# Local features placed from SBUF to SBUF, weights turned beforehand, preparation fused into the first feed-forward stage

### What does this kernel compute?

```python
x = x + 0.5 * _L0_ffn_ref(_layernorm(x), w1, b1, w2, b2)      # binary weights, gelu
x = x + _L0_attn_ref(_layernorm(x), ...)                      # local windows + latents
x = x + 0.5 * _L0_ffn_ref(_layernorm(x), w1, b1, w2, b2)
x = x + 0.5 * _L1_ffn_ref(_layernorm(x), weight, gamma, beta) # ternary weights
x = x + _L1_attn_ref(_layernorm(x), ...)                      # relative positions
x = x + 0.5 * _L1_ffn_ref(_layernorm(x), weight, gamma, beta)

# _L0_ffn_ref: w1 (1024, 256), w2 (256, 1024)
bw = mean(abs(w), axis=1, keepdims=True) * sign(w)
out = gelu(x @ bw1.T + b1) @ bw2.T + b2

# _L0_attn_ref: 16 heads of 16 features
Q, K, V = x @ wq, x @ wk, x @ wv            # window of 64 keys back, blocks of 64
GQ = x @ wgq                                # 8 latent heads of 16
GK, GV = pool16(x @ wgk), pool16(x @ wgv)   # 64 latents
out = (sigmoid(gate_l(Q)) * local(Q, K, V) + sigmoid(gate_r(Q)) * (remote(GQ, GK, GV) @ r_out_w)) @ w_out
```

### Which lines change?

Weights reach the kernel in the layout that the program wants (turned, ordered by row of the tables, padded), so nothing turns them on the chip. The preparation is no stage any more: its loads, moments, signs and magnitudes stand in the first feed-forward stage. In the local attention the columns of wq, wk and wgq are ordered so that each projected block can be copied by one DMA for each part from its 128 partitions to 16 (or 32) partitions of Qp, Kp or GQ4. The jobs of the projection and the order of transfers change; the latent queries are waited for by half. In the second feed-forward stage and the first ternary layer, the transposes of the relative attention's weights are gone, the splits of these weights by GpSimd stand earlier, and the mean of the ternary weights is summed by a matmul.

```diff
-def prep_phase(nc, G, A, L):
...
 def ffn_phase(nc, G, r, beside=None, A=None):
...
+            if r == 0:
+                rows = A["x"].rearrange("b (t p) d -> p (b t) d", p=P)
+                w1 = A["w1t"].rearrange("(k p) h -> p k h", p=P)
+                w2 = A["w2t"].rearrange("(m p) d -> p m d", p=P)
+                sp.dma_start(G.x[:, 0:CT, :], rows[:, 0:CT, :]).then_inc(s["x_in0"], 16)
+                sp.dma_start(G.w1t[:, :, 0:HID // 2], w1[:, :, 0:HID // 2]).then_inc(s["w1_in0"], 16)
+                sp.dma_start(G.x[:, CT:NT, :], rows[:, CT:NT, :]).then_inc(s["x_in1"], 16)
+                sp.dma_start(G.w1t[:, :, HID // 2:HID], w1[:, :, HID // 2:HID]).then_inc(s["w1_in1"], 16)
+                sp.dma_start(G.b1[:, :], A["b1"]).then_inc(s["b1_in"], 16)
+                for half in range(2):
+                    these = slice(half * MH // 2, (half + 1) * MH // 2)
+                    sp.dma_start(G.w2t[:, these, :], w2[:, these, :]).then_inc(s[f"w2_in{half}"], 16)
...
+                    beside.gpsimd_early(pool, G)
...
+                    pool.wait_ge(s["hlo"], MH - 2)
                 beside.gpsimd(pool, G)
...
+            def signs1(half):
+                cols = slice(half * HID // 2, (half + 1) * HID // 2)
+                act.wait_ge(s[f"w1_in{half}"], 16)
+                for k in range(KD):
+                    nc.scalar.activation(G.sw1T[:, k, cols], G.w1t[:, k, cols], ACT.Sign).then_inc(s["signs1"], 1)
+
+            def signs2(q):
+                act.wait_ge(s[f"w2_in{q // 2}"], 16)
+                nc.scalar.activation(G.sw2T[:, 2 * q:2 * q + 2, :], G.w2t[:, 2 * q:2 * q + 2, :], ACT.Sign).then_inc(s["signs2"], 1)
...
+            if r == 0:
+                act.wait_ge(s["seen1"], 1)
+                root(1)
+                load_table(nc, G, ACT.Gelu)
+                signs1(1)
+                signs2(0)
+                act.wait_ge(s["b1_in"], 16)
+                act.wait_ge(s["a1"], 1)
             for n in range(NN):
...
+                if r == 0 and n in (1, 3, 5):
+                    signs2((n + 1) // 2)
...
+            if r == 0:
+                see(0)
+            rooted(0)
             normalise(0, range(CT))
+            if r == 0:
+                magnitudes(0)
             for k in range(KD):
                 low_part(0, k)
+            if r == 0:
+                see(1)
+                column_means(0)
+            rooted(1)
             normalise(1, range(CT))
             if r == 0:
-                row_sums(0)
+                magnitudes(1)
...
 class LocalTables:
...
+        pieces = [(self.w[:, k, at:at + 448], self.all_h[:, k, at:at + 448], self.all_l[:, k, at:at + 448])
+                  for k in range(KD) for at in (0, 448)]
...
 def local_phase(nc, G, A, L):
...
-        JOBS = [("gq", 0, 0), ("gq", 0, 1), ("q", 0, 0), ("k", 0, 0), ("q", 1, 0), ("k", 1, 0), ("g", 0, 0), ("q", 0, 1),
-                ("k", 0, 1), ("q", 1, 1), ("k", 1, 1), ("gate", 0, 0), ("v", 0, 0), ("v", 2, 0), ("v", 4, 0), ("v", 6, 0)]
+        JOBS = [("q", 0, 0), ("q", 1, 0), ("k", 0, 0), ("k", 1, 0), ("gq", 0, 0), ("gq", 0, 1), ("g", 0, 0), ("q", 0, 1),
+                ("q", 1, 1), ("k", 0, 1), ("k", 1, 1), ("gate", 0, 0), ("v", 0, 0), ("v", 2, 0), ("v", 4, 0), ("v", 6, 0)]
...
-            def write_features(c):
-                cols = slice(c * 512, c * 512 + 512)
-                for x, pair in enumerate(((QH, QL), (KH, KL))):
-                    for part, src in enumerate(pair):
-                        sp.dma_start(FD[x, part, :, cols].rearrange("(k p) t -> p k t", p=P), src[:, :, cols]
-                                     ).then_inc(s["feat_out"], 16)
-
-            def load_features(c):
-                for x, (dst, first, order) in enumerate(((Qp, 0, (0, 0, 1)), (Kp, WIN, (0, 1, 0)))):
-                    for slot in range(2):
-                        for k, part in enumerate(order):
-                            r = 64 * slot + HD * k
-                            at = first + c * 512
-                            sp.dma_start(dst[r:r + HD, :, at:at + 512],
-                                         bass.AP(FD.tensor, (((2 * x + part) * D) + 8 * HD * slot) * S + c * 512,
-                                                 [[S, HD], [HD * S, 8], [1, 512]])).then_inc(s[f"feat_in{c}"], 16)
-
+            def place_features(kind, m, c):
+                j = JOBS.index((kind, m, c))
+                dst, first, order = (Qp, 0, (0, 0, 1)) if kind == "q" else (Kp, WIN, (0, 1, 0))
+                at = first + c * 512
+                sp.wait_ge(s["pj_d"], dves(j))
+                for k, part in enumerate(order):
+                    r = 64 * m + HD * k
+                    sp.dma_start(dst[r:r + HD, :, at:at + 512], parts_of(j)[part]).then_inc(s[f"feat_in{c}"], 16)
+
+            def place_latent(c):
+                j = JOBS.index(("gq", 0, c))
+                sp.wait_ge(s["pj_d"], dves(j))
+                for k in range(4):
+                    sp.dma_start(GQ4[32 * k:32 * k + 32, :, c * 512:c * 512 + 512], parts_of(j)[k // 2]
+                                 ).then_inc(s[f"gq_in{c}"], 16)
+
+            for kind in ("q", "k"):
+                for m in range(KD):
+                    place_features(kind, m, 0)
             for c in range(2):
-                sp.wait_ge(s["pj_d"], dves(c))
-                for part, src in enumerate((GQH, GQL)):
-                    sp.dma_start(GD[part, :, c * 512:c * 512 + 512], src[:, c * 512:c * 512 + 512]).then_inc(s["gq_out"], 16)
-            sp.wait_ge(s["gq_out"], 64)
-            for j in range(4):
-                sp.dma_start(GQ4[32 * j:32 * j + 32, :, :],
-                             bass.AP(GD.tensor, j // 2 * P * S, [[S, 32], [32 * S, 4], [1, S]])).then_inc(s["gq_in"], 16)
-            for c in range(2):
-                sp.wait_ge(s["pj_d"], dves(SECOND_HALF if c else FIRST_HALF))
-                write_features(c)
-                sp.wait_ge(s["feat_out"], 64 * (c + 1))
-                load_features(c)
+                place_latent(c)
+            for kind in ("q", "k"):
+                for m in range(KD):
+                    place_features(kind, m, 1)
...
-                    pe.wait_ge(s["gq_in"], 16 * 4)
+                pe.wait_ge(s[f"gq_in{g}"], 16 * 4)
...
 def bit_phase(nc, G, r, x, mv, A=None, out=None, weights=None):
...
-            if weights:
-                for g in range(4):
-                    for n in range(2):
-                        for k in range(KD):
-                            src = weights.wn[:, 2 * g + n, k * P:k * P + P] if g < 3 else weights.wpn[:, n, k * P:k * P + P]
-                            last = nc.tensor.transpose(weight_bank(g)[:, (2 * n + k) * P:(2 * n + k) * P + P], src, G.ident[:, :])
-                    last.then_inc(s["wtr"], 1)
...
 class RelTables:
     def gpsimd(self, pool, G):
...
+        pool.wait_ge(s["rows_in"], 48)
+        for k in range(KD):
+            for at in (0, 384):
+                do(nc.gpsimd.tensor_copy(self.wTh[:, k, at:at + 384], self.wT[:, k, at:at + 384]))
+                both(self.wTl[:, k, at:at + 384], self.wT[:, k, at:at + 384], self.wTh[:, k, at:at + 384], ALU.subtract)
...
+def layouts(own, back):
...
+    w["w1t"], w["w2t"] = a["L0_ffn_w1"].T, a["L0_ffn_w2"].T
+    by_row = _np.arange(D).reshape(KD, 8, HD).transpose(0, 2, 1).reshape(D)
+    by_latent_row = _np.arange(P).reshape(4, 32).T.reshape(P)
+    w["w_local"] = _np.concatenate([a["L0_attn_wq"][:, by_row], a["L0_attn_wk"][:, by_row], a["L0_attn_wv"],
+                                    a["L0_attn_wgq"][:, by_latent_row]], 1)
```

More of the change, by code:

```diff
@@ L230, in ffn_phase @@
         sums = sb("sums", [P, CT, 6])
+        first = sb("first", [P, NT, 6]) if r == 0 else None
         psT = ps("psT", [P, 512])
@@ L262, in high_part @@
                 nc.scalar.activation(xhi[:, i % 2, k, :], turned(i, k), ACT.Copy).then_inc(s["xhi"], 1)
+            if r == 0:
+                act.wait_ge(s["eps"], 2)
+                load_root_table(nc, G)
+                act.wait_ge(s["seen0"], 1)
+            root(0)
+            if r == 0:
+                signs1(0)
+            else:
+                root(1)
             for k in range(KD):
                 high_part(0, k)
+            if r == 0:
+                act.wait_ge(s["seen1"], 1)
+                root(1)
+                load_table(nc, G, ACT.Gelu)
[3 more added lines that the diff above has]
+                act.wait_ge(s["a1"], 1)
             for n in range(NN):
                 i, m = divmod(n, MH)
+                if r == 0 and n == MH // 2:
+                    act.wait_ge(s["a1"], 2)
                 act.wait_ge(s["H"], n + 1)
@@ L287, in _, with rooted, see, magnitudes @@
         def _(dve):
-            dve.wait_ge(s["sd"], 1)
-            step(dve, nc.vector.reciprocal(rstd[:, :], sd[:, :]), Count(s["rstd"]))
+            def rooted(half):
+                tiles = slice(half * CT, (half + 1) * CT)
+                dve.wait_ge(s["sd"], half + 1)
```

(175 more changed lines are left out.)

213 lines of the change are left out of this document (85 added, 128 removed), and 5 rows, old and new, of the table _INS.

### What did one profiled run look like?

One profiled execution on the slowest core, in us unless ns is written; L12 is line 12 of the kernel. 1 busy time (PEld: TensorE's weight loads), 2 busy tenths in 40 slices (PEclk: granted clock), 3 DMA queues, 4 the chain that ended last, 5 costly groups with the idle time before them and its releaser, 6 DMA issues. The chain is left out here.

```text
span 514.2 us, 14377 instructions; the slowest of 8 cores (505.0 to 514.2 us)
## 1 busy us (share of the span) xinstructions
PE 411.9 (80%) x6054; PEld 273.4 (53%) x6054; DVE 328.1 (64%) x565; ACT 228.6 (44%) x343; POOL 143.2 (28%) x239
## 2 busy tenths in 40 slices
PE   0799589475889969937599999979589989998964
PEld 0556345332356736625476797966355545554442
DVE  3676787355786766878866641469767868881045
ACT  1577433120454338826031505023257767777822
POOL 3107084000000010860870511005523544344000
PEclk9979969876999989977689999995559989999985
DMA  8350016983120014100005245568650464412001
GB/s 219 77 114 3 0 40 166 123 164 44 35 50 4 3 32 87 36 0 2 6 31 183 85 98 116 143 133 209 181 137 34 118 163 119 107 69 74 3 1 41
DMA packets 65262, 41.79 MB, mean 81 GB/s; under 512 B 42312, under 2 KB 62254, under 8 KB 65134
## 3 DMA queue, kind: packets, MB, share of 16 engines
q1 hardware_dynamic: 63918, 34.58, 30.5%
q0 software_dynamic: 1280, 6.29, 3.3%
HBM read 24.20 MB, written 15.55 MB: 77 GB/s over the span
## 5 line engine op out<-in xcount | busy, mean ns | idle before, releaser
L2462 DVE TENSOR_REDUCE a1c_nm<-a1c_S 128x1 f32<-128x1024 f32 x58 | 68.8, 1218 | 14.1 <-PE a1c_S L2516 14.1
L2389 ACT ACTIVATE a1c_PT<-a1c_ST 128x1024 f32<-128x1024 f32 x51 | 52.2, 1023 | 11.4 <-PE a1c_ST L2516 11.3
L2024 DVE TENSOR_TENSOR a1b_G<-a1b_k,a1b_G 64x512 f32<-64x512 f32 x24 | 16.5, 689 | 31.6 <-PE a1b_k L2033 31.6
L2407 ACT ACTIVATE a1c_Pb<-a1c_S,a1c_nm 128x192 f32<-128x192 f32 (+1 forms) x58 | 24.0, 416 | 27.5 <-DVE a1c_nm L2462 27.5
L385 DVE TENSOR_TENSOR f_hlo<-f_h,f_hhi 128x512 f16<-128x512 f32 x32 | 25.6, 800 | 15.1 <-ACT f_hhi L278 15.1
L2333 POOL DMA_DIRECT2D a_band<-a1c_Pb x16 | 9.2, 574 | 92.8 <-ACT a1c_Pb L2407 92.8
L2342 POOL TENSOR_TENSOR a1c_lt<-a1c_lt 128x256 f32<-128x256 f32 (+5 forms) x56 | 31.7, 566 | 4.4
L2452 DVE COPY a1c_PbT<-a1c_T 96x512 f32<-96x512 f32 x32 | 21.9, 684 | 14.7 <-PE a1c_T L2548 14.5
L272 ACT ACTIVATE f_h<-f_psH,b,a 128x512 f32<-128x512 f32 x32 | 24.9, 777 | 9.9 <-PE f_psH L419 9.7
L2516 PE MATMUL a1c_S<-a1c_KR,a1c_Q 54*32 54x512 f16 (+14 forms) x434 | 27.2, 378 | 2.3 <-ACT a1c_Pb L2407 2.3
L2516 PE MATMUL a1c_ST<-a1c_Q,a1c_KR 56*128 56x512 f16 (+5 forms) x140 | 21.4, 312 | 9.3 <-DMA a1c_Q<-a1c_mhl 4.9
(11 more groups left out here) (416 smaller groups left out, 1081.9 us busy)
## 6 DMA issues: line engine op xcount, KB each, us to landing
a_band<-a1c_Pb POOLq DMA_DIRECT2D x16, 384.0 KB, 3.4
a_bias<-a1b_G SPq DMA_DIRECT2D x8, 384.0 KB, 5.8
a1c_Dt<-a_band SPq DMA_DIRECT2D x16, 126.0 KB, 2.8
a_Qp<-a_features SPq DMA_DIRECT2D x12, 128.0 KB, 4.8
a_Kp<-a_features SPq DMA_DIRECT2D x12, 128.0 KB, 8.7
a1c_Q<-a_qk SPq DMA_DIRECT2D x24, 64.0 KB
a1c_KL<-a_qk SPq DMA_DIRECT2D x24, 64.0 KB
a1c_KR<-a_qk SPq DMA_DIRECT2D x24, 64.0 KB
```

Of the source, the lines that this page charges most:

```text
L2389: nc.scalar.activation(PT[:, q % 8, :, :], place(q), ACT.Exp).then_inc(s["exp"], 1)
L2407: nc.scalar.activation(Pb[:, band_slot(t), w0:GW], own_scores(t)[:, I * P - 32 + w0:I * P - 32 + GW], ACT.Exp, bias=nm[:, n % 2, col:col + ...
L2462: nc.vector.tensor_reduce(nm[:, n % 2, col:col + 1], own_scores(t), AX.X, ALU.max, negate=True).then_inc(s["max"], 1)
```

### How long did it take before?

| what | value |
|---|---|
| time, median of 3 | 515.2 us (512.58 to 516.87) |
| profiled execution: time, span of its slowest core | 516.05 us, 514.2 us |
| spans of the 8 cores | 505.0 to 514.2 us |
| TensorE / VectorE / ScalarE / GpSimd busy | 80% / 64% / 44% / 28% |
| DMA: moved, mean rate | 41.79 MB, 81 GB/s |
| HBM read, written | 24.20 MB, 15.55 MB |
| DMA packets, of these under 512 B, under 2 KB | 65262, 42312, 62254 |
| mean granted TensorE clock, slowest core | 0.875 |

### What happened to the run time?

Change in run time: -1.6%.

The changed kernel takes 505.92 us, the median of 4 runs (503.02 to 507.32), against 514.76 us before: a ratio of 0.9838, with a 95% interval of 0.9805 to 0.9871, or 8.8 us less. In the profiled execution the slowest core spans 505.0 us instead of 514.2, and the mean of the 8 cores fell by 11.5 us, from 509.6 to 498.1.

What follows compares the result with a forecast made beforehand. The prediction took a serial opening and the local attention's waits for Kp, with DMA engines full, to bound the stages changed. Its terms, 12 - 1 + 12 + 1.5, gave about 25 us less: 490 us, range 480 to 500.

Steps and rivals of the forecast that it cites:

- the term of 12 us for this stage: Local attention: no store, no wait for it, loads starting at the first projected block; 12 us less.
- 32 us were forecast: Local attention: the 4 MB left to copy in pieces of 1 KB needs about 32 us at 125 GB/s.
- the landing of the second half, 14.5 us earlier: Local attention: the last half of the features lands near 107 instead of 121.5 us.
- this hold of 5 us: Local attention: latent queries queue behind the first half's features, holding the latent scores from 87.0 us to about 92.
- The store that fell away: Local attention: no store of 1 MB of features and 0.5 MB of latent queries, and no wait for it.
- Opening, 12 us forecast: Opening: weights turned beforehand and halved loads let normalising start near 5 us; first gelu 12 us earlier than 27.5 us.
- 15 to 16 us: Opening: start of the first gelu, put there by the landing of w1.
- Signs of w2, taken by ScalarE inside the first feed-forward loop: First feed-forward loop: signs of w2 inside it give about 1 us back.
- Weights no longer turned and evacuated in the ternary stage: First ternary stage: turning, evacuating and late splitting of weights vanish, 1 to 2 us less.
- The way to end slower, SBUF copies at half the rate: Local attention: copies into 16 partitions at half rate, 4 MB taking 64 us, about 521 us in all; slower: chance 0.03.

Runs made afterwards that it cites:

- the changed kernel's second profile: The changed kernel run once more with no edit, beside the other follow-up runs on one chip: 505.48 us, ratio 0.9819 to the kernel before.

### Why was the prediction wrong?

The forecast was 490 us (480 to 500), 25 us less; measured were 505.9, 8.8 us less. The direction was right, the sum nearly three times too large. The main cause of the shortfall is the order of the copies in the local attention. The step that failed worst is the term of 12 us for this stage, which came to 3.7: the copies of the latent queries stood behind 12 others in the queue and held everything behind them. With only these eight copies moved forward the kernel took 497.8 us instead of 505.5.

The gain that was measured has two parts. With the local attention's store and load put back and the rest of the change kept, the kernel took 510.2 us, a ratio of 0.9931 to the kernel before, so about 3.5 us are the rest of the change and 4.7 the direct placing. The largest gain in one stretch is the opening's, 9.7 us (the first gelu starts at 17.6 us instead of 27.3 on the mean core), but the first and the second feed-forward stage and the ternary stage are 2.0, 1.2 and 0.8 us longer than before.

- **Local attention, 12 us forecast, 3.7 measured (68.2 to 64.5 us).** The rate of the copies and their end were nearly right: the 32 copies of 128 KB, 4.2 MB, took 34 us, which is 123 GB/s, where 32 us were forecast, and on the slowest core they ended about 44.5 us after the stage's start (an estimate from the rates: 18 GB/s in the slice of 1.6 us from 102.2 us on, nothing behind it), where 43 were forecast (107 us, with the stage's start at 64.0). The step from there to the scores was wrong. The forecast read the gain from the landing of the second half, 14.5 us earlier, and took 12 of it. It noted that the latent queries queue behind the first half's 12 feature copies, but carried this hold of 5 us no further than the latent scores. They were held for 6.0 to 6.9 us. In TensorE's program all later work stands behind these scores, so the first half's local scores start 42.0 us after the stage's start, where they started at 38.8 before with a wait of their own. The second half's scores then follow once VectorE has reduced the first half's, not when their data land: on the slowest core the copies were done about 8 us before these scores began at 110.7 us, and VectorE was busy for 7.86 of the 8 us from 110 us on. With the copies of the latent queries moved between the q and k blocks, and nothing else changed, the stretch fell from 64.9 to 58.2 us and the kernel from 505.5 to 497.8 us. The stretch is then 10.0 us below the kernel before, near the 12 of the forecast. The Trainium skill, "DMA: Bandwidth & Descriptors", section "Queues, rings and completion order", says that each DMA engine takes its descriptors in the order of the ring; the runs agree, since moving eight issues forward in one queue moved their landing and removed the wait.
- **What the forecast of a 5 us hold left out.** The wait also cost clock. TensorE was busy for 3.75 us of the 10 us window with the wait, and the granted clock was 0.86 in that window and 0.80 in the next; four latent matmuls behind the wait took 1.86 us, near the lower level of 1.2 GHz. With the wait gone the clock was 1.00 in both windows and the same matmuls took 1.03 us. The kernel before paid this twice, behind its two waits for Kp (1.89 us for four matmuls each).
- **Store and load put back: 510.2 us beside 505.5.** The direct placing is worth 4.7 us as ordered by the change, on the mean core over all executions 3.9 (503.0 against 499.1). What is left against the kernel before is the ratio of 0.9931, on the mean core 4.8 us over all executions (507.9 to 503.0). The store that fell away was larger than forecast, 2.1 MB of features instead of 1 MB: with 0.5 MB of latent queries that is the 2.6 MB by which the writes to memory fell (15.55 to 12.93 MB). No term of the sum was worked out from it.
- **Opening, 12 us forecast, 9.7 measured.** The forecast placed the first gelu by the landing of w1, and read x on one early core. w1 did not set it: on the core with x at 4.44 us, ScalarE waited 0.75 us for the first half of w1 and not at all for the second. The first gelu starts 11.6 to 12.4 us after the landing of x on all eight cores, behind the second half's moments, their root, a table load and three signs; of these the forecast named the signs, and priced none. So it is partly luck that 15 to 16 us is near the 16.1 to 17.1 us of the four cores on which x lands early. x lands between 4.4 and 8.2 us; the slowest core is the one with x at 8.21 and the first gelu at 19.8. Before, a late x cost less: four cores with x at 6.1 to 7.7 us had their first gelu at 27.8 us on the mean, the four with x at 4.6 to 5.2 us at 26.8.
- **Signs of w2, taken by ScalarE inside the first feed-forward loop: 1 us back forecast, 2.0 measured** (36.0 to 38.0 us from the first gelu to the next stage). The sums of magnitudes of w2 in their new layout, 1.93 us each of two on VectorE against 1.21 before, are 1.4 us of added work there; that they make the difference was not tried.
- **Weights no longer turned and evacuated in the ternary stage, 1 to 2 us forecast, none measured.** The stretch after the ternary stage's root went from 55.0 to 55.8 us, and the feed-forward stage ahead from 43.8 to 45.0. With GpSimd's splits of the weights moved back from the feed-forward stage into the ternary stage, the first of the two stretches in time lost 1.3 us, the second gained 1.8, and the kernel stayed at 505.7 us against 505.5. So the splits cost about the same in either place, and their move is not the missing gain. With them back, the stretch after the root is 57.5 us, 2.5 more than before although the transposes are gone; why it is longer stays open.
- **The way to end slower, SBUF copies at half the rate, did not occur:** the copies ran at 123 GB/s, against 124 to 128 GB/s in windows of the kernel before, where the features were loaded from memory.

### What carries over to other kernels?

When a store and a load become one copy, the queue is free earlier but is one queue still: order the copies by when their consumer stands in its engine's program, not by when the producer makes them. Here eight copies of latent queries, moved ahead of six copies of keys, were worth 7.7 us, nearly as much as the whole change. And a gain read from the landing of the last transfer is only real if nothing in front of it in the consumer's order waits longer than before; count each wait from the start of its stage, on every core.

### What was not expected of the hardware?

Copies from 128 partitions of SBUF into 16 or 32 others, in pieces of 1 KB, filled the DMA engines at the same rate as the loads from memory did. The DMA view of the changed kernel, core 5, from 60 to 125 us (shares in tenths and GB/s in 40 slices, then copies with their time to landing):

```profile
DMA  0000007999999999999999999800000000000000
GB/s 0 0 5 0 0 0 173 124 122 120 122 121 121 121 132 154 149 148 141 124 123 126 122 137 113 96 18 0 0 0 10 0 5 0 0 0 10 0 0 0
...
a_Qp<-a_QH SPq DMA_DIRECT2D x8, 128.0 KB, 7.3
a_Kp<-a_KH SPq DMA_DIRECT2D x8, 128.0 KB, 9.4
...
a_GQ<-a_GQH SPq DMA_DIRECT2D x4, 128.0 KB, 7.7
a_GQ<-a_GQL SPq DMA_DIRECT2D x4, 128.0 KB, 8.2
```

The slices with copies into 16 partitions run mostly at 120 to 126 GB/s, those in the middle, where the latent queries go into 32 partitions, at 132 to 154, with the engines at 9 tenths in both. So leaving memory out saved a store and a wait, but a copy into these partitions took as long as the load that it replaced.

VectorE's subtraction of two operands in SBUF took 1028 ns beside GpSimd's splits and 827 with the splits moved away, on core 7; on the eight cores it was 1021 to 1036 and 827 to 921 ns. The Trainium skill, "SBUF — State Buffer", section "SBUF: two separate sides", says that a VectorE instruction with two inputs in SBUF and a GpSimd instruction that reads SBUF shut each other out of a port pair that they share. The run agrees in direction, and GpSimd's own subtractions for the low parts of the weight took 1210 ns each on core 7 in the feed-forward stage and 912 in the ternary stage.

On some cores TensorE paused ahead of the last matmul of the V projection, while the DMA engines were full, with no releaser but "issue" in the records. Core 5 of the changed kernel:

```profile
102.52 0.27 PE L1073 MATMUL a_Z<-a_all_h,a_XL 128*128 128x256 f16 x1 [3.19 <-issue]
```

It was 2.64 us on core 6, 1.27 on core 1, 0.45 on cores 0 and 4, and none on the other three. The cores with the two long pauses have a local stretch of 67.2 and 66.6 us, the others 62.5 to 64.2. The pause goes with the change's order of copies: it is there on 7 cores in the changed kernel's second profile and on all 8 with the splits of weights moved back, and on none in the kernel before, with the store and load put back, or with the latent queries' copies moved forward. On the mean core it is 1.0 and 1.2 us in the two profiles of the changed kernel, so about 1 us of the 6.7 that moving those copies gained in the local stretch is this pause. What makes it was not tried.
